# The router's product in four column groups with a folding sum, and small operations moved to GpSimd

## What was changed

The router's matrix becomes the stationary operand, 32 columns (16 of them zeros) for each of the four blocks of 128 inputs. Each block's product, with 256 tokens moving, is written to another 32 partitions of one PSUM bank, in columns that the transposes also use. ScalarE copies the four parts to SBUF (parts), and one step later TensorE sums them with a folded identity as moving operand (router_sums). VectorE takes the best from the logits in place. The scale operations, the scale of the results and the copies of the best two go from VectorE to GpSimd, and top runs a step later.

```diff
-        wt, at_, bmt, wr = carve([((2, HK, H), F16), ((2, HK, AR), F16), ((H,), F32), ((HK, E_RT), F32)])
+        wt, at_, bmt = carve([((2, HK, H), F16), ((2, HK, AR), F16), ((H,), F32)])
...
-        lg_c = [sb(f"lg_c{s}", [P, NT, E_RT]) for s in range(2)]
+        wr = sb("wr", [P, HK, SLOT])
+        fold = sb("fold", [P, E_RT])
+        lg_parts = sb("lg_parts", [P, CHUNK])
...
+        PARTS = XPOSE[0][:, 0:CHUNK]
...
-            def x_reduce(c, s):
+            def x_scales(c, s):
                 pool.wait_ge(x_max_ready, c - 1)
                 nc.gpsimd.partition_all_reduce(x_max_all[s][:], x_max[s][:], P, RMAX).then_inc(x_reduced, 1)
+                pool.wait_ge(x_reduced, c - 1)
+                nc.gpsimd.tensor_scalar(x_expo[s][:], x_max_all[s][:].bitcast(I32), float(30 * EXP_ONE), None, ALU.max).then_inc(x_expo_ready, 1)
+                pool.wait_ge(x_expo_ready, c - 1)
+                nc.gpsimd.tensor_scalar(x_unscale[s][:], x_expo[s][:], float(-TOP * EXP_ONE), None, ALU.add).then_inc(x_unscale_ready, 1)
+                nc.gpsimd.tensor_scalar(x_scale[s][:], x_expo[s][:], -1.0, float((TOP + 2 * BIAS) * EXP_ONE),
+                                        ALU.mult, ALU.add).then_inc(x_scale_ready, 1)
+
+            def result_scale(c, s):
+                pool.wait_ge(x_unscale_ready, c - 1)
+                pool.wait_ge(rows_ready, NT * c - NT)
+                nc.gpsimd.tensor_tensor(un_cond[s][:], x_unscale[s][:].bitcast(F32), col(unscale, LIN_W).bitcast(F32),
+                                        ALU.mult).then_inc(un_cond_ready, 1)
+
+            def best_places(c, s):
+                pool.wait_ge(place_found, c * NT + NT)
+                nc.gpsimd.tensor_copy(best[:, c * NT:(c + 1) * NT, :], best_c[s][:, :, 0:K_TOP])
+                nc.gpsimd.tensor_copy(chosen[:, :, c * NT:(c + 1) * NT],
+                                      best_i_c[s][:, :, 0:K_TOP].rearrange("p t r -> p r t")).then_inc(top_ready, 1)
 
             reduce_max(1, LIN_W, SH_UP)
             reduce_max(2, SH_UP, RT_UP)
             pool.wait_ge(scale_ready, 1)
-            for c in range(2, NC):
-                x_reduce(c, c % 2)
-                if c == NC // 2 + 1:
+            x_scales(2, 0)
+            for c in range(1, NC):
+                if c + 1 < NC:
+                    result_scale(c + 1, 1 - c % 2)
+                if c + 2 < NC:
+                    x_scales(c + 2, c % 2)
+                if c + 1 == NC // 2:
                     reduce_max(3, RT_UP, C_ALL)
+                if c > 1:
+                    best_places(c - 2, c % 2)
 
             reduce_max(4, C_ALL, C_ALL + 1)
+            for s in range(2):
+                best_places(NC - 2 + s, s)
...
+                    act.wait_ge(un_cond_ready, c - 1)
...
+            def parts(c):
+                act.wait_ge(parts_ready, c + 1)
+                if not (isinstance(c, int) and c == 0):
+                    act.wait_ge(logit_ready, c)
+                nc.scalar.copy(lg_parts[:], PARTS).then_inc(parts_copied, 1)
+
             def cond_step(i, s, first=False):
                 c = 2 * i + s
                 cond_T(c - 1, i - 1 + s, 1 - s, first)
+                parts(c - 1)
...
-            gelus(0, 0, SH_FIRST, early=True, blocks=range(1, EM))
+            gelus(0, 0, SH_FIRST, early=True, blocks=range(1, 2))
+            parts(NC - 1)
+            gelus(0, 0, SH_FIRST, early=True, blocks=range(2, EM))
...
+            nc.vector.tensor_reduce(fold[:], ident[:].rearrange("p (k e) -> p e k", e=SLOT)[:, 0:E_RT, :], AX_X, ALU.add).then_inc(fold_ready, 1)
+            nc.vector.memset(wr[:, :, E_RT:], 0.0).then_inc(logit_copied, 1)
...
             def top(c, s):
+                at = c * NT
                 dve.wait_ge(logit_ready, c + 1)
-                nc.vector.tensor_copy(lg_c[s][:], LOGIT[:, 0:NT * E_RT].rearrange("p (t e) -> p t e", t=NT)).then_inc(logit_copied, 1)
-                dve.wait_ge(logit_copied, c + 1)
-                nc.vector.tensor_copy(lg[:, bass.ds(c * NT, NT), :], lg_c[s][:])
+                nc.vector.tensor_copy(lg[:, at:at + NT, :], LOGIT[:, 0:NT * E_RT].rearrange("p (t e) -> p t e", t=NT)).then_inc(logit_copied, 1)
+                dve.wait_ge(logit_copied, c + 2)
+                if c > 1:
+                    dve.wait_ge(top_ready, c - 1)
                 for t in range(NT):
-                    nc.vector.max(best_c[s][:, t, :], lg_c[s][:, t, :]).then_inc(best_ready, 1)
+                    nc.vector.max(best_c[s][:, t, :], lg[:, at + t, :]).then_inc(best_ready, 1)
                 dve.wait_ge(best_ready, c * NT + NT)
-                nc.vector.tensor_copy(best[:, bass.ds(c * NT, NT), :], best_c[s][:, :, 0:K_TOP])
                 for t in range(NT):
-                    nc.vector.max_index(best_i_c[s][:, t, :], best_c[s][:, t, :], lg_c[s][:, t, :]).then_inc(place_found, 1)
-                dve.wait_ge(place_found, c * NT + NT)
-                nc.vector.tensor_copy(chosen[:, :, bass.ds(c * NT, NT)],
-                                      best_i_c[s][:, :, 0:K_TOP].rearrange("p t r -> p r t")).then_inc(top_ready, 1)
+                    nc.vector.max_index(best_i_c[s][:, t, :], best_c[s][:, t, :], lg[:, at + t, :]).then_inc(place_found, 1)
...
-            def x_scales(c, s):
-                dve.wait_ge(x_reduced, c - 1)
-                nc.vector.tensor_scalar(x_expo[s][:], x_max_all[s][:].bitcast(I32), float(30 * EXP_ONE), None,
-                                        ALU.max).then_inc(x_expo_ready, 1)
-                dve.wait_ge(x_expo_ready, c - 1)
-                nc.vector.tensor_scalar(x_unscale[s][:], x_expo[s][:], float(-TOP * EXP_ONE), None, ALU.add)
-                nc.vector.tensor_scalar(x_scale[s][:], x_expo[s][:], -1.0, float((TOP + 2 * BIAS) * EXP_ONE),
-                                        ALU.mult, ALU.add).then_inc(x_scale_ready, 1)
-
             def x_low(c, s):
                 dve.wait_ge(x_half, c - 1)
-                nc.vector.tensor_tensor(un_cond[s][:], x_unscale[s][:].bitcast(F32), col(unscale, LIN_W).bitcast(F32), ALU.mult)
...
-                for at in lots[1:2] if masked else lots[0:1]:
+                for at in lots[1:] if masked else lots:
                     lot_maxima(at)
-                x_scales(c + 2, s)
-                for at in lots[2:] if masked else lots[1:]:
-                    lot_maxima(at)
-                top(c - 1, 1 - s)
+                if c > 1:
+                    top(c - 2, s)
...
-                low_routed(2 * c - NC)
-                if more:
-                    x_scales(c + 2, s)
-                low_routed(2 * c - NC + 1)
-                top(c - 1, 1 - s)
+                for e in range(2):
+                    low_routed(2 * c - NC + e)
+                top(c - 2, s)
...
+            top(NC - 2, 0)
...
             def cond_transposes(c, s, first=False):
+                if not first:
+                    pe.wait_ge(parts_copied, c)
                 for t in range(NT):
                     pe.wait_ge(rows_ready, NT * c + t + 1)
                     if not first:
...
             def router_products(c, s, first=False):
                 pe.wait_ge(condT_ready, NT * c + NT)
                 if not first:
-                    pe.wait_ge(logit_copied, c)
+                    pe.wait_ge(parts_copied, c)
+                for k in range(HK):
+                    last = mm(PARTS[k * SLOT:(k + 1) * SLOT, :], wr[:, k, :], hid[s][:, k, :], start=True, stop=True)
+                last.then_inc(parts_ready, 1)
+
+            def router_sums(c):
+                pe.wait_ge(parts_copied, c + 1)
+                pe.wait_ge(logit_copied, c + 1)
                 for t in range(NT):
-                    for k in range(HK):
-                        last = mm(LOGIT[:, t * E_RT:(t + 1) * E_RT], hid[s][:, k, t * P:(t + 1) * P], wr[:, k, :],
-                                  start=(k == 0), stop=(k == HK - 1))
+                    last = mm(LOGIT[:, t * E_RT:(t + 1) * E_RT], lg_parts[:, t * P:(t + 1) * P], fold[:], start=True, stop=True)
                 last.then_inc(logit_ready, 1)
 
             def cond_step(c, i, s, first=False):
                 adapter_inputs(c, i, s, whole=first)
+                if not first:
+                    router_sums(c - 2)
...
+            router_sums(NC - 2)
             shared_up(0, 0, first=True, blocks=range(1))
             cond_transposes(NC - 1, 1)
             shared_up(0, 0, first=True, blocks=range(1, 3))
             router_products(NC - 1, 1)
             shared_up(0, 0, first=True, blocks=range(3, EM))
+            router_sums(NC - 1)
```

More of the change, by code:

```diff
@@ L22 @@
 E_SH, E_RT = 2, 16
+SLOT = P // HK
 K_TOP = 2
@@ L264, in adaln_moe_kernel @@
         x_max_found, x_max_ready, x_reduced = sem("x_max_found"), sem("x_max_ready"), sem("x_reduced")
+        x_unscale_ready, un_cond_ready = sem("x_unscale_ready"), sem("un_cond_ready")
         x_expo_ready, x_scale_ready = sem("x_expo_ready"), sem("x_scale_ready")
@@ L272, in adaln_moe_kernel @@
```

(12 more changed lines are left out.)

## The computation

```python
def cond(x, W, A, Bm, scalings, adapter_idx):          # W 512x512, A 8x16x512, Bm 8x512x16
    h = einsum('btd,od->bto', x, W)
    xa = einsum('btd,brd->btr', x, A[adapter_idx])
    return h + einsum('btr,bor->bto', xa, Bm[adapter_idx]) * scalings[adapter_idx]

def ffn(x):
    xt = x.reshape(4096, 512)
    shared = einsum('ted,edh->th', gelu(einsum('th,ehd->ted', xt, Wsh_up)), Wsh_down)
    probs = softmax(xt @ W_router, axis=-1)             # W_router 512x16
    top_v, top_i = top_k(probs, 2)
    gate = sum(one_hot(top_i, 16) * top_v[..., None], axis=1)
    routed = einsum('ted,edh->th', gelu(einsum('th,ehd->ted', xt, Wrt_up)) * gate[:, :, None], Wrt_down)
    return shared + routed

out = x + ffn(cond(x, ...))
```

## Baseline

| | |
|---|---|
| median of 3 runs | 645.34 us |
| the profiled execution's own time | 645.63 us |
| its span | 643.9 us |
| PE (TensorE) busy | 620.9 us, 96% |
| PEld (its weight loads) busy | 430.5 us, 67% |
| DVE (VectorE) busy | 428.0 us, 66% |
| ACT (ScalarE) busy | 323.7 us, 50% |
| POOL (GpSimd) busy | 171.0 us, 27% |
| mean granted clock of TensorE | 0.992 |

### Its profile

The page is one execution under the profiler, slowest core; times in us unless marked ns, Lnnn a source line. Parts: engine busy times, 40 slices in busy tenths (PEclk is TensorE's granted clock), DMA queues, the critical chain, the costliest instruction groups (busy, mean ns, idle before and its releaser), DMA issues.

```text
span 643.9 us, 13313 instructions
## 1 busy us (share of the span) xinstructions
PE 620.9 (96%) x4116; PEld 430.5 (67%) x4117; DVE 428.0 (66%) x820; ACT 323.7 (50%) x487; POOL 171.0 (27%) x254
## 2 busy tenths in 40 slices
PE   4999999999999999989999999999999999999995
PEld 2566666666666677557777777777777777757662
DVE  2768989999878983535555555555555553698985
ACT  0356467676775522335555555555555554334340
POOL 1000000000001002223333333333333305777760
PEclk8999999999999999989999999999999999999998
DMA  7699974343335345465555555555555538999976
GB/s 280 270 380 421 421 254 163 130 163 131 124 112 190 99 131 163 144 235 162 163 163 163 163 163 162 158 158 156 161 161 158 158 114 288 348 307 392 394 280 243
DMA packets 49477, 135.62 MB, mean 211 GB/s; under 512 B 6000, under 2 KB 6000, under 8 KB 47024
## 3 DMA queue, kind: packets, MB, share of 16 engines
q1 hardware_dynamic: 38016, 97.86, 40.7%
q0 software_dynamic: 11440, 37.50, 21.0%
HBM read 86.31 MB, written 49.02 MB: 210 GB/s over the span
## 4 chain that ended last, share of the span: by engine, by line
PE 82%; DVE 6%; DMA 5%; POOL 3%; issue 2%; ACT 1%; SPq 0%; POOLq 0%; ACTq 0%; DVEq 0%
PE bank L1447 16%; PE bank L1428 16%; PE bank L1279 12%; PE bank L1369 9%; PE bank L1356 7%; PE bank L1412 5%; PE bank L1287 4%; PE bank L1304 4%; POOL rtw L587 3%; PE bank L1268 3%; PE bank L1437 3%; PE bank L1295 2%; PE bank L1342 1%; DMA region<-w_r 1%; DMA region<-xc_dram,slot_idx 1%
## 5 line engine op out<-in xcount | busy, mean ns | idle before, releaser
L1156 DVE SCALAR_TENSOR_TENSOR region<-bank,scale,region 128x512 f16<-128x512 f32 x79 | 59.3, 751 | 118.5 <-ACT region L789 118.5
L1447 PE MATMUL bank<-rtw,tmp 128*128 x474 | 116.4, 382 | 0.9 <-issue 0.7
L1428 PE MATMUL bank<-rtw,region 128*128 x948 | 116.7, 273 | 0.0
L1428 PEld LDWEIGHTS bank<-rtw,region 128*128 128x128 f16 x948 | 93.0, 98 | 10.3
L567 POOL DMA_INDIRECT region<-xc_dram,slot_idx x79 | 78.0, 988 | 61.3 <-POOL slot_idx L564 61.3
L1369 PE MATMUL bank<-shw,hid 128*128 128x512 f16 x384 | 86.2, 379 | 2.5 <-DVE rtw L1223 2.0
L1356 PE MATMUL bank<-act_in,shw 128*128 128x256 f16 x768 | 87.6, 273 | 0.1
L1356 PEld LDWEIGHTS bank<-act_in,shw 128*128 128x128 f16 x768 | 75.0, 98 | 12.7 <-issue 0.7
L796 ACT ACTIVATE region<-bank,un_dn 128x512 f32<-128x512 f32 x79 | 54.3, 688 | 57.1 <-PE bank L1447 57.1
L587 POOL DMA_INDIRECT rtw<-r_dram,pos x64 | 68.2, 1066 | 41.0 <-issue 37.6
L1447 PEld LDWEIGHTS bank<-rtw,tmp 128*128 128x128 f16 x474 | 46.5, 98 | 40.2 <-issue 2.8
(11 more groups left out here) (160 smaller groups left out, 798.3 us busy)
## 6 DMA issues: line engine op xcount, KB each, us to landing
r_dram<-region SPq DMA_DIRECT2D x79, 256.0 KB
rtw<-rt_w SPq DMA_DIRECT2D x16, 1024.0 KB, 10.9
act_in<-xT SPq DMA_DIRECT2D x16, 512.0 KB, 4.0
xc_dram<-rows SPq DMA_DIRECT2D x16, 512.0 KB, 3.9
xcT_dram<-hid SPq DMA_DIRECT2D x16, 512.0 KB, 2.9
rtw<-x_rows SPq DMA_DIRECT2D x15, 512.0 KB, 5.1
rtw<-xcT_dram SPq DMA_DIRECT2D x10, 512.0 KB, 5.4
out<-rtw SPq DMA_DIRECT2D x9, 512.0 KB, 5.1
```

What stands on the lines that cost most here:

```text
L1156: nc.vector.scalar_tensor_tensor(xgT[s][:, 1], R_XT[s][:].rearrange("p (k t) -> p k t", k=HK), col(scale, C_ALL).bitcast(F32), xgT[s][:, 0 ...
L1428: last = mm(R_UP[s][:, 0:D], xgT[s][:, xp, k, :], rtw[:, bass.ds(e, 1), w0:w0 + D].rearrange("p a d -> p (a d)"), start=(k == 0 and n == 0 ...
L1447: last = mm(R_DN[s][:], midT[s][:, xp, m, :], rtw[:, bass.ds(e, 1), w0:w0 + H].rearrange("p a h -> p (a h)"), start=(m == 0 and n == 0), s ...
```

## A guess before measuring

The prediction took TensorE to bound the kernel while the conditioning chunks run. 12.5 us gained, less 1.5 and 2.5 given back, made about 8.5 us less: 637 us, in 8 of 10 cases between 630 and 646.

## Timing with the edit

Run time went up by 14.7%.

The changed kernel takes 739.66 us (median of 10 runs, 737.24 to 742.94), the kernel before 644.95 us (10 runs, 643.0 to 647.33). The ratio is 1.147, with a 95% interval of 1.1445 to 1.1495: some 94.7 us slower. The profiled execution took 736.33 us, its span is 734.4 us.

The account below looks back on a forecast made before the run.

Parts of the forecast that it names:

- That TensorE bounds the first stage before the change: While the conditioning chunks run, TensorE sets the pace: 40.00 of 40.00 us busy between 100 and 140 us, VectorE 37.56.
- That the column groups run side by side and take 0.6 us, and the two folding products 0.46 us: Router in each step on TensorE: together 1.06 us instead of 1.86.
- The strongest way to the other side: Router's column groups run one after the other: 2.4 us a step instead of 1.86, 655 us with the longer tail.
- GpSimd has room, and its scales are wanted a step later: Small operations moved from VectorE, some 1.1 us a step, fit on GpSimd; no loss was forecast for them there.
- theory A: Formed after the measurement: GpSimd stands still 6 to 10 us at each turn, two a step, in a loop with ScalarE's scaling.
- 0.8 us less in each step: Router's saving on TensorE in each of 15 or 16 steps of the first stage: about 12.5 us.
- What was given back: Losses off the gain: perhaps 1.5 us to transfers near 60 us, some 2.5 us waiting for one-hot masks at the stage's end.

## Review

### Why the prediction was wrong

The prediction was 637 us, faster; measured were 739.66 us, 94.7 us slower than before. Its steps in turn:

**That TensorE bounds the first stage before the change: right.** It was busy 40.00 of 40.00 us from 100 to 140 us, and the chain of a step in the kernel before is TensorE alone.

**That the column groups run side by side and take 0.6 us, and the two folding products 0.46 us: right in kind, and the folding products were sized a little low.** The eight records of the four products, each with a duration near 0.4 us, start and end within 0.64 us; the four records of the sums take 0.51 to 0.59 us at full clock. Together that is 1.15 to 1.23 us for 1.86 in the kernel before. Where TensorE set the step with the new form, the step was 10.20 us instead of 10.87, 0.67 us less; forecast were 0.8. The strongest way to the other side, groups one after the other, did not happen. The Trainium skill, "TensorE: Matmul & The Clock Gate", Part 3 (Packing small matmuls), has products in different column groups run concurrently; the trace agrees, with these 0.64 us for f32 products of 256 columns in four groups.

**"GpSimd has room, and its scales are wanted a step later": this is the step that failed, and the main cause.** It counted the engine's busy time (27% of the span) and not what stands between its operations. At each turn between the maximum over partitions and a TENSOR_SCALAR or the like a MODIFY_POOL_CONFIG appears in GpSimd's trace, and the engine stands idle about 5.9 us on the way to the maximum and 6.7 to 7.1 us on the way from it, 9.9 to 10.8 us in the first five steps. (The Trainium skill, "GPSIMD Engine Reference", section 2.1, has this instruction load other code, at about 6 us; the trace agrees on the way to the maximum and has more on the way from it.) The kernel before had its 14 maxima over the tokens in a row, with no turn among them; behind its last maximum its trace has one, 8.18 us idle ahead of an IOTA, which the prediction did not read. The change puts ordinary operations behind every one, so each step has two turns. GpSimd's queue alone then sets the step: the maximum 0.4 us, 6.9 us idle, the ordinary operations 1.3 us, 5.9 us idle. That takes 14.3 to 14.7 us later in the stage and 17.2 to 18.4 us early in it, against 10.87 us of a step before; one step, in which a maximum over the weights adds two more turns, took 27.7 us.

That the turns stand in a loop with ScalarE's scaling, as theory A had it, the trace does not bear out. Behind the scales come 1.2 us of scaling on ScalarE and 1.3 us for the low part and 1.2 us for the next chunk's maxima on VectorE, and then GpSimd's input lies ready some 2.5 us before its maximum starts. In one step it was ready at 169.63 us, before the engine's last ordinary operation, and the turn behind that still took 5.81 us:

```profile
169.48 0.15 DVE L971 TENSOR_SCALAR x_max<-x_max 128x1 int32<-128x1 int32 x1
...
171.98 0.18 POOL L553 TENSOR_TENSOR un_cond<-x_unscale,unscale 128x1 f32<-128x1 f32 x1 [7.16 <-issue]
177.97 0.38 POOL L542 PARTITION_ALL_REDUCE x_max_all<-x_max  x1 [5.81 <-issue]
```

In an earlier step the input came only 0.15 us before the maximum, and the gap was 6.00 us. So this turn did not wait for its input. Nor does TensorE's lower clock, 0.80 to 0.91 in this stage, set the step: up to 258 us the trace names none of its products among what GpSimd waited for.

Four runs carry this: with the moves alone, the router as before, the kernel took 733.5 us, 89.7 of the 94.7 us lost; with all of the change kept, but the maximum over partitions left out, 650.99 us; with the kernel before and one COPY nobody reads behind each of the 14 maxima 643.62 us, and with a TENSOR_SCALAR in the COPY's place 712.76 us. The last pair shows that a turn costs where nothing waits for the operation, and the run without the maximum that the moved operations, with their lengths and their waits, cost nothing of this size without the turns. How the gaps depend on the transfers was not tried on its own, and the traces leave it open. Of the gaps at turns in the changed kernel, in that with the moves alone and in that with the TENSOR_SCALAR, up to 250 us, all of over 8 us stood beside a DMA share of 0.51 or more, but gaps of 6.0 and 7.0 us stood beside 0.8. With the unread TENSOR_SCALAR it was mostly the other direction that grew: 8.2 to 10.3 us ahead of the maxima from 66.77 to 116.71 us, and 6.7 to 7.3 us ahead of the TENSOR_SCALARs from 73.96 us on.

**"0.8 us less in each step", taken as a saving of time: it failed as well, by the order of TensorE's queue.** With the router's new form alone and the small operations on VectorE as before, the kernel took 652.08 us, 8 us more. The sums of a chunk stood ahead of the linear products and wait until VectorE has copied the previous chunk's logits out of their bank, the last thing VectorE does in a step; a wait late in TensorE's step (the router's products before had it) became one early in it. That made a loop of 11.3 us, longer than the 10.87 us that TensorE needed before, in the steps from 106 us on; from 65 to 106 us a step took 10.2 us. And near 48 us VectorE had waited 5.2 us for a chunk of x; its late copy held TensorE up for 3.9 us, and the clock fell to its lower level:

```profile
51.58 1.01 PE L1339 MATMUL bank<-fold,lg_parts 128*128 128x16 f32 x4 [3.90 <-DVE lg L886]
...
52.42 5.28 PE L1306 MATMUL bank<-region,arena 128*128 128x512 f16 x12
...
58.47 1.07 ACT L685 COPY hid<-bank 128x512 f32<-128x512 f32 x2 [5.96 <-PE bank L1324]
```

With the sums moved behind the second half of the products, and nothing else, the kernel took 637.35 us. So the order was worth about 15 us where TensorE and VectorE set the step. VectorE stayed below the step of 10.20 us there, as the prediction had it, and that with the small operations still on it (38.7 of 40 us busy), so the moves were not needed for the router's gain. In the changed kernel GpSimd sets it, and the router's new form with this order adds only 5 us to the 89.7 us of the moves.

**What was given back: about right in size, in another shape.** For the longer way to the one-hot masks 2.5 us were forecast, and 1.5 us for transfers early in the stage. In the kernel with the sums moved TensorE waits 2.1 us for the masks instead of 1.2, and 1.6 us once ahead of the sums, on ScalarE, 2.5 us more in all. The wait of VectorE for x grew from 6.2 to 8.6 us; how much of that reached the end is not shown.

That this last kernel, at 637.35 us, lands on the forecast time is luck and no support for the forecast: it has none of the moves, and another order.

### What to carry to other kernels

Busy time does not hold what an engine does between two operations of different kinds: before a small operation goes to GpSimd, look at what stands before and behind it in its queue, and count the turns between a maximum over partitions and TENSOR_SCALAR or TENSOR_TENSOR at 6 to 11 us each, as they were here; put such operations in one block, or leave them to the engine that had them. When a product is moved or split, follow every wait in front of it to its new place in the queue: the same wait for a bank was free late in the step and set the step's length early in it. An idle time that names no one ("issue") ahead of a tiny operation is worth a query for what the sequencer ran there.

### What was not expected of the hardware

- On GpSimd a COPY behind the maximum over partitions costs no turn (14 of them: 643.62 us against 643.83), a TENSOR_SCALAR does (712.76 us against 645.19).
- The turn has no fixed length: 9.9 to 10.8 us idle ahead of the first five TENSOR_SCALARs in the changed kernel, with a DMA share of 0.63 to 1.01 beside them, 6.7 to 7.1 us later on, once of these beside a share of 0.80.
- In the changed kernel the turn on the way to the maximum did not wait for its input: the gap behind the last ordinary operation was 5.7 to 6.2 us, whether the input came 8.3 us before the maximum or 0.15 us.
- Four f32 products of 256 columns in four column groups take 0.64 us together; four full-width f32 products of 256 columns in the kernel before took 1.9 us.
- In the kernel with the column groups alone, after 3.9 us of idle time of TensorE, the granted clock was 0.50 (1.2 GHz) from 51.58 to 57.50 us, and 12 products of 512 columns took 5.28 us instead of 2.75.
